# Last attention stage: the splitting of the row maxima and the gate's multiply on GpSimd, and the value matmuls of a key pair issued at one slot in eight

## The diff under test

The two folds' splits (four small operations on 32x128) leave VectorE for GpSimd; VectorE keeps the copy from PSUM. The gate leaves VectorE too, as two operations on GpSimd (multiply, then add). On TensorE both blocks of a key are applied at slot 3 of the eight, one after the other.

```diff
     def gpsimd(self, g):
+        def fold(b, half):
+            if b < NB:
+                g.wait_ge(self.mt_put, 2 * b + half + 1)
+                g.wait_ge(self.mx_out[1 - half], 16 * (b + half))
+                g.step(g.e.tensor_copy(mp[:, 0, :], mt[:, :]))
+                g.settle()
+                g.step(g.e.tensor_tensor(mt[:, :], mt[:, :], mp[:, 0, :], ALU.subtract))
+                g.settle()
+                g.step(g.e.tensor_copy(mp[:, 1, :], mt[:, :]))
+                g.settle()
+                g.e.tensor_tensor(mp[:, 2, :], mt[:, :], mp[:, 1, :], ALU.subtract).then_inc(self.mp_put, 1)
+
+        def gate(b):
+            if b < NB:
+                k = b % 2
+                g.wait_ge(self.tanh, b + 1)
+                g.e.tensor_tensor(self.F[:, :], self.F[:, :], self.G[:, k], ALU.mult).then_inc(self.tanh_g, 1)
+                g.wait_ge(self.tanh_g, b + 1)
+                g.e.tensor_tensor(self.G[:, k], self.F[:, :], self.G[:, k], ALU.add).then_inc(self.g_put, 1)
...
+        fold(0, 0)
         for b in range(NB + 1):
+            fold(b, 1)
             heads(b + 2, 0)
             first_part(b + 2, 0)
             other_parts(b + 2, 0)
...
             other_parts(b + 2, 1)
+            fold(b + 1, 0)
             values(b + 1)
+            gate(b)
...
     def tensor(self, pe):
...
-                if j == 3 and (b < NB or key == 0) and 8 * b + key:
-                    apply((8 * b + key - 1) // 8, (8 * b + key - 1) % 8, n)
+                if j == 3 and n == 0 and (b < NB or key == 0) and 8 * b + key:
+                    for half in range(2):
+                        apply((8 * b + key - 1) // 8, (8 * b + key - 1) % 8, half)
...
     def vector(self, v):
...
                 v.e.tensor_copy(mt[:, :], ps[0:32, 6, 0:128]).then_inc(self.mt_put, 1)
-                v.wait_ge(self.mt_put, f + 1)
-                v.wait_ge(self.mx_out[1 - half], 16 * (b + half))
-                v.step(v.e.tensor_copy(mp[:, 0, :], mt[:, :]))
-                v.settle()
-                v.step(v.e.tensor_tensor(mt[:, :], mt[:, :], mp[:, 0, :], ALU.subtract))
-                v.settle()
-                v.step(v.e.tensor_copy(mp[:, 1, :], mt[:, :]))
-                v.settle()
-                v.e.tensor_tensor(mp[:, 2, :], mt[:, :], mp[:, 1, :], ALU.subtract).then_inc(self.mp_put, 1)
...
-        def gate(b):
-            G = self.G[:, b % 2].rearrange("p c h -> p (c h)")
-            v.wait_ge(self.tanh, b + 1)
-            v.e.scalar_tensor_tensor(G, self.F[:, :].rearrange("p c h -> p (c h)"), 1.0, G, ALU.add,
-                                     ALU.mult).then_inc(self.g_put, 1)
...
-                if slot == 46:
-                    gate(b)
```

More of the change, by code:

```diff
@@ L1255, in __init__ @@
          self.exp, self.pv, self.oe, self.oe_read, self.on, self.roped, self.unturned, self.back, self.oc, self.f_put,
-         self.gated, self.x1_put, self.tanh, self.g_put) = (k.sem(f"full_{n}") for n in (
+         self.gated, self.x1_put, self.tanh, self.tanh_g, self.g_put) = (k.sem(f"full_{n}") for n in (
              "blanked", "va", "hm", "rotated", "added", "part0", "rest", "part1", "rested", "vm", "vb", "vput",
              "seen", "maxed", "foldt", "mt", "mp", "weighed", "exp", "pv", "oe", "oe_read", "on", "roped", "unturned",
-             "back", "oc", "f", "gated", "x1", "tanh", "g"))
+             "back", "oc", "f", "gated", "x1", "tanh", "tanh_g", "g"))
         def sb(name, shape, dt=F32):
@@ L1334, in gpsimd @@
     def gpsimd(self, g):
-        rot, part, m4 = self.rot, self.part, self.m4
+        rot, part, m4, mt, mp = self.rot, self.part, self.m4, self.mt, self.mp
         g.step(g.e.memset(self.VA[:, :, :], 0.0))
@@ L1624, in vector @@
     def vector(self, v):
-        ps, mx, mt, mp = self.k.ps, self.mx, self.mt, self.mp
+        ps, mx, mt = self.k.ps, self.mx, self.mt
         def blank(j):
```

## The program it belongs to

```python
xn = _layernorm(x, axis=-1)
s = _L1_attn_ref(xn, ...)        # 16 heads of 8 channels, 512 keys
g = _silu(_L1_ffn_ref(xn, ...))
x = x + s * g

# _L1_attn_ref
q = apply_rope(proj(Wq, bq), rope)
k = apply_rope(proj(Wk, bk), rope)
v = apply_rope(proj(Wv, bv), rope)
scores = jnp.einsum('bhqd,bhkd->bhqk', q, k) / math.sqrt(hd)
probs = jax.nn.softmax(scores, axis=-1)
out = jnp.einsum('bhqk,bhkd->bhqd', probs, v)
out = apply_rope(out, -rope)
return out.transpose(0, 2, 1, 3).reshape(B, N, DIM) @ Wo.T + bo
```

## The kernel as it stood

| what | value |
|---|---|
| time, median of 3 runs | 3196.48 us (3193.71 to 3199.73) |
| profiled execution, its time / its span | 3192.22 us / 3190.4 us |
| busy over the span | PE 88%, DVE 75%, ACT 56%, POOL 40% |
| stretch 2500.8 to 2556.8 us, one batch of the last stage | PE 54.48, DVE 49.06, ACT 39.14, POOL 17.22 us busy; granted clock 1.00 |
| the same stretch one and two batches later | PE 54.44 and 54.49, DVE 49.06 and 49.07 us busy |

### One profiled run, no edit

One profiled execution on the slowest core, in us unless ns is written; L12 is line 12 of the kernel. 1 busy time (PEld: TensorE's weight loads), 2 busy tenths in 40 slices (PEclk: granted clock), 3 DMA queues, 4 the chain that ended last, 5 costly groups with the idle time before them and its releaser, 6 DMA issues.

```text
span 3190.4 us, 55549 instructions
## 1 busy us (share of the span) xinstructions
PE 2816.7 (88%) x20718; PEld 1521.5 (48%) x20844; DVE 2405.2 (75%) x5151; ACT 1792.1 (56%) x4719; POOL 1271.7 (40%) x1196
## 2 busy tenths in 40 slices
PE   4868999997986999998894999996699999999998
PEld 3734666664432666665342566663133333333332
DVE  8547898974877889894685666653888888888883
ACT  3325776764323777675223666652166676776676
POOL 0018989882006989894001111111132323323222
PEclk8988999999998999999897999997699999999999
DMA  6620111111000111111001111101343433424320
GB/s 147 142 73 19 30 36 25 36 25 31 1 21 13 25 36 25 36 25 36 7 1 53 37 40 40 34 14 42 100 127 84 113 102 98 117 78 122 87 82 15
DMA packets 165820, 173.55 MB, mean 54 GB/s; under 512 B 22123, under 2 KB 153365, under 8 KB 161045
## 3 DMA queue, kind: packets, MB, share of 16 engines
q1 hardware_dynamic: 156958, 162.66, 19.4%
q10 hardware_dynamic: 8592, 7.31, 0.7%
HBM read 85.27 MB, written 55.31 MB: 44 GB/s over the span
## 4 chain that ended last, share of the span: by engine, by line
PE 74%; DVE 12%; ACT 6%; issue 3%; DMA 2%; POOL 1%; SPq 1%; POOLq 0%; ACTq 0%; DVEq 0%
PE ps L492 7%; PE ps L1471 7%; PE ps L104 7%; PE ps L1446 6%; PE ps L1461 6%; PE ps L526 4%; PE ps L512 4%; PE ps L544 3%; PE ps L504 3%; PE ps L755 3%; PE ps L483 3%; PE ps L761 3%; PE ps L767 3%; DVE h_mx L1651 2%; ACT l_pm L566 2%
## 5 line engine op out<-in xcount | busy, mean ns | idle before, releaser
L1651 DVE TENSOR_REDUCE h_mx<-ps 128x1 f32<-128x512 f32 x1024 | 646.1, 682 | 68.7 <-PE ps L1446 68.6
L1576 ACT ACTIVATE h_pt<-ps 128x512 f32<-128x512 f32 x1024 | 549.0, 601 | 219.7 <-PE ps L1461 218.2
L566 ACT ACTIVATE l_pm<-ps,l_nmx 128x128 f32<-128x128 f32 x1024 | 360.6, 379 | 206.2 <-DVE l_nmx L639 206.2
L1446 PE MATMUL ps<-h_ks,h_qs 96*128 96x512 bf16 x1024 | 397.4, 390 | 38.3 <-DMA h_ks<-in_ones 24.3
L1461 PE MATMUL ps<-h_qs,h_ks 96*128 96x512 bf16 x1024 | 386.8, 383 | 2.9 <-ACT h_pt L1576 2.6
L471 POOL TENSOR_TENSOR l_t<-l_t 128x1024 f32<-128x1024 f32 x128 | 302.5, 2363 | 58.9 <-DVE l_t L630 58.8
L492 PE MATMUL ps<-l_wq,R 128*128 128x512 f32 x512 | 262.1, 637 | 67.5 <-DVE l_t L630 43.2
L435 POOL TENSOR_TENSOR l_pm<-l_pm,l_rc 128x1024 f32<-128x1024 f32 x128 | 243.1, 1899 | 133.5 <-DVE l_rc L655 132.2
L1471 PE MATMUL ps<-h_pt,h_va 128*32 128x512 f32 x2048 | 272.4, 604 | 0.0
L464 POOL TENSOR_TENSOR l_t<-l_t,l_inv 128x1024 f32<-128x1024 f32 x128 | 243.7, 1904 | 0.0
L622 DVE TENSOR_TENSOR l_t<-ps,l_tc 128x512 f32<-128x512 f32 x256 | 171.6, 670 | 79.8 <-PE ps L492 79.0
(11 more groups left out here) (214 smaller groups left out, 5788.7 us busy)
## 6 DMA issues: line engine op xcount, KB each, us to landing
qk_scratch<-h_part SPq DMA_DIRECT2D x96, 384.0 KB, 3.5
h_qs<-qk_scratch SPq DMA_DIRECT2D x16, 1152.0 KB
h_ks<-qk_scratch SPq DMA_DIRECT2D x16, 1152.0 KB
c_w<-in_taps SPq DMA_DIRECT2D x16, 1024.0 KB, 7.6
l_vs<-l_vt SPq DMA_DIRECT2D x32, 512.0 KB, 5.7
l_vs<-l_vt SPq DMA_DIRECT2D x32, 384.0 KB, 3.7
a_xin<-in_x SPq DMA_DIRECT2D x16, 256.0 KB, 5.9
s_scratch<-m_s ACTq DMA_DIRECT2D x16, 256.0 KB, 6.1
```

The lines of the kernel that those rows point to most:

```text
L566: ins = a.e.activation(self.PM[:, k, w8, :], ps[:, 4 + half, 128 * (w8 % 4):128 * (w8 % 4) + 128], ACT.Exp, bias=self.nmx[:, k, w8:w8 + 1] ...
L1446: pe.e.matmul(ps[:, at % 3, :], QS[0:KR, k, h, 128 * qt:128 * qt + 128], KS[0:KR, k, h, :], start=True, stop=True).then_inc(self.seen, 1)
L1576: a.e.activation(self.PT[:, key % 2, j, n, :], ps[:, 3 + at % 3, :], ACT.Exp, scale=1.0 / math.sqrt(8.0)).then_inc(self.exp, 1)
L1651: v.e.tensor_reduce(mx[:, b % 2, u:u + 1], ps[:, at % 3, :], AX, ALU.max, negate=True).then_inc(self.maxed, 1)
```

## Measured

Slower: a run takes 0.69% more time than it did.

The kernel became slower: 3216.37 us, median of 6 runs (3209.0 to 3217.72), against 3193.52 us for 6 runs of the kernel before beside it. The ratio is 1.0069 with a 95% interval of 1.0052 to 1.0085. The profiled execution spans 3214.6 us (3190.4 us before), at a mean granted clock of 0.953 (0.955 before).

The account below looks back on a forecast made before the run. The prediction took TensorE's issue to bound most of a batch, VectorE after folds; 1.5 us from the moves plus 1.0 from the burst gave 2.5 us a batch, 40 us over 16 batches, hence 3156 us, range 3124 to 3190.

Parts of the forecast that it names:

- TensorE's issue sets the pace: Last stage, 56.0 us a batch: TensorE's issue bounds most of it, with value groups four slots apart standing 2.83 us apart.
- the size of the starving: At the end of a 2 us burst VectorE and ScalarE run dry for a moment, leaving 1.0 of 1.6 us a batch.
- The saving: On TensorE, two value groups back to back save a change between scores and values: 0.2 us a key, 1.6 a batch.
- the strongest way to a slower time: Bursts starve VectorE by over 0.4 us a key, 51 us against some 24 from folds: 3223 us; slower had chance 0.12.
- ScalarE was said to run dry too: At the burst's end ScalarE, like VectorE with three banks, runs dry for a moment and then sets the next scores' pace.
- less work on VectorE: Taking splits and gate from VectorE shortens the path only at the pile-ups after the folds, counted as 1.5 us a batch.
- the 3.7 us counted: Work leaving VectorE in a batch: two splits of 1.5 us and a gate of 0.69 us.
- GpSimd would do the splits in time: A split on mostly idle GpSimd takes about 2.4 us, its parts wanted some 3.5 us later, so nothing waits.

## Afterwards

### Why the prediction was wrong

**The cause.** The slowdown comes from issuing both value groups of a key at one slot, as a burst. That edit alone took the kernel before from 3194 to 3231.78 us; the moves to GpSimd alone took it to 3179.91 us. In both kernels with bursts TensorE is faster at the value matmuls, and its readers are starved. While TensorE is in a burst of 1.85 us it makes no scores. VectorE and ScalarE have at most three finished scores each to live on, then stand idle, and TensorE can't repay that after the burst, because it may again be only three scores ahead and so runs at the readers' pace. The timeline of the kernel after shows it from slot 11 to 19, a key in which VectorE has only maxima: it does eight of them in 4.87 us and runs out at 2544.86 us, 1.35 us into the next burst (2543.51 us); its next score comes at 2545.94 us. That is 1.08 us of waiting, 5.95 us in all; with the groups four slots apart it was twice 2.48 us of maxima and 0.35 us of waiting, 5.66 us.

TensorE isn't held up at the bursts themselves, though the value matmuls of the second block now come four slots sooner after their exponentials: over the last stage of the kernel after, its value matmuls have no idle time before them (busy us, mean ns, idle before).

```profile
L1496 PE MATMUL ps<-h_pt,h_va 128*32 128x512 f32 x2048 | 246.6, 598 | 0.0
```

That it is the readers, and not the burst by itself, was shown by halving the columns that both read: then the same burst made the kernel faster, 3158.46 against 3166.69 us with the groups four slots apart. And that the reserve of finished scores counts, not the length of the unbroken burst, was shown by putting one slot's scores between the two groups: that kernel took 3226.31 us, slower than the burst itself, with waits of 0.31 and 0.84 us on VectorE.

**Which reader.** Both, in different keys. In each slot a score for ScalarE and one for VectorE is made, and eight slots are a key. The table has the time from one key's value group (the burst, or the first of its two groups) to the next key's, over one batch, worked out from starts in the chains of waits; "moves alone" has the splits and the gate on GpSimd and the groups four slots apart; "light" means that 256 of 512 columns are read.

| from slot to slot | on ScalarE after the burst, besides exponentials | moves alone | whole change | whole change, maxima light | moves alone, both light | whole change, both light |
|---|---|---|---|---|---|---|
| 35 to 43 | copy | 7.12 | 7.32 | 7.32 | 7.08 | 6.93 |
| 43 to 51 | tanh | 5.66 | 5.95 | 5.94 | 5.66 | 5.41 |
| 51 to 59 | copy | 6.10 | 6.33 | 6.33 | 6.10 | 5.95 |
| 59 to 3 | none | 7.22 | 7.54 | 6.97 | 7.22 | 6.97 |
| 3 to 11 | copy, cast | 7.02 | 7.24 | 7.24 | 6.96 | 6.98 |
| 11 to 19 | none | 5.66 | 5.95 | 5.43 | 5.65 | 5.42 |
| 19 to 27 | two copies | 9.48 | 9.54 | 9.53 | 9.48 | 9.32 |
| 27 to 35 | two casts | 6.83 | 7.41 | 7.41 | 6.73 | 7.19 |
| sum | | 55.09 | 57.28 | 56.17 | 54.88 | 54.17 |

The burst costs something in every key, 2.19 us a batch, 35 us over 16 batches. With light maxima only the two keys without extra ScalarE work get shorter; the other six stay within 0.01 us. So VectorE sets two keys, and ScalarE by itself is enough to hold the other six. Whether VectorE by itself would hold some of the six too isn't shown, as no run lightened the exponentials alone; from slot 43 to 51 its eight maxima and wait make 5.95 us as well. The Trainium skill, in "PSUM — Partial Sum Buffer", section "Engine vs sequencer instructions", says that ScalarE's queue is strictly first in, first out. The trace agrees: in the kernel after, from slot 51 to 59, the copy of the value sums (0.62 us) stands between the fourth and the fifth exponential, and the fifth starts behind it. Before the change this copy waited for the group at slot 7, in a time when ScalarE had no score to read; after it the sums are ready early, and the copy falls into the time in which ScalarE is catching up. The groups of instructions over the last stage show it (busy us, mean ns, idle before), first of the kernel before, then of the kernel after:

```profile
L1582 ACT COPY h_oe<-ps 128x512 f32<-128x512 f32 x64 | 37.5, 586 | 42.8 <-PE ps L1471 42.7
```

```profile
L1608 ACT COPY h_oe<-ps 128x512 f32<-128x512 f32 x64 | 38.7, 605 | 1.1 <-PE ps L1496 1.1
```

The waits ahead of the copies went from 42.8 to 1.1 us, and those ahead of the exponentials from 219.7 to 293.4 us.

**Point by point.**

- The prediction held that TensorE's issue sets the pace in most of a batch, and counted a shorter value group as a gain. For groups four slots apart this was right: the 2.83 us for four slots stand in the trace, and with the splits and the gate on GpSimd, halving both readers' columns took a batch only from 55.09 to 54.88 us. It doesn't carry over to a burst. VectorE was busy for 2.48 of each 2.83 us, and TensorE's lead only just covered one group; with bursts the batch rose to 57.27 us, though the value matmuls were busy for 15.4 us of it instead of 17.1. The Trainium skill, in "Perfetto Trace Analysis", section "Identifying the Most-Contended Engine", says that the busy time of matmuls is no good measure of how close TensorE is to its limit. The trace agrees: PE is busy for 54.44 us of a batch before (97%) and for 55.22 us after (96%), with the same matmuls, though after the change its readers set the pace.
- The step that failed is the size of the starving. The prediction saw that a burst of 2 us is as long as three maxima, and took only 0.6 us a batch off a saving of 1.6, a net gain of 1.0. With full readers the burst cost 2.19 us a batch (55.09 to 57.28); with light ones it saved 0.71 (54.88 to 54.17). So the starving is worth some 2.9 us a batch. The three maxima aren't a full reserve when the burst starts, since the first is already under way, and after the burst a score for the exponentials comes first: VectorE ran out 1.35 us into the burst and waited 1.08 us in such a key, not for a moment.
- The saving was taken at 0.2 us a key, without a row for it. With light readers a key without other work went from 5.66 to 5.41 us, 0.25 us; over a batch 0.71 us are left of it.
- That bursts starve VectorE by over 0.4 us a key and nothing makes it up was named as the strongest way to a slower time, 3223 us, with a chance of 0.12 for slower. The mechanism is the one that was measured. That 3223 lies so near to 3216 us is in part luck: it set 51 us for the bursts against 24 us for the moves, and measured were some 35 us (0.27 us a key in the mean, 2.19 / 8) against 14.
- ScalarE was said to run dry too, but all was priced by VectorE's maxima, and ScalarE alone is enough to hold six of the eight keys.
- The moves were judged rightly in direction, and too well: 1.5 us a batch were counted for less work on VectorE, and 0.91 us were measured (56.00 to 55.09 us). Between the chains of the kernel before and of the moves alone, the gate gives 0.27 us (5.93 to 5.66 us from slot 43 to 51), the split after slot 35 gives 0.62 us (14.58 to 13.96 us from slot 27 to 43), and the split after slot 3 nothing (14.24 us from slot 59 to 11 in both). The work that left VectorE was also less than the 3.7 us counted, some 3.3 us: the split after slot 35 took 1.51 us in the kernel before (2554.07 to 2555.58 us), but the one after slot 3 only 1.09 us, as its first cast took 0.21 us and not 0.63:

```profile
2524.39 0.21 DVE L1662 CAST h_mp<-h_mt 32x128 bf16<-32x128 f32 x1
...
2525.20 0.28 DVE L1668 TENSOR_TENSOR h_mp<-h_mt,h_mp 32x128 bf16<-32x128 f32 x1
```

- That GpSimd would do the splits in time held: 1.62 us for one, where 2.4 us were estimated, with nothing seen waiting for them.

What wasn't tried is a burst with the copy of the value sums placed elsewhere on ScalarE, so how much of ScalarE's six keys is the copy's place alone is open.

### What to carry to other kernels

Before joining two pieces of a producer's work, compare the joined piece with what its readers have in reserve when it starts, that is finished tiles times the reader's time for one, less the one under way; here a lead of three tiles of 0.6 us bore 1.0 us of other work and didn't bear 1.85 us. Where the readers have little slack (here VectorE was busy for 2.48 of each 2.83 us), spreading the producer's other work evenly can be worth more than the issue time that joining it saves. And look at each reader's queue for work that used to hide in its waits: what comes early may land in the time when the reader has to catch up.

### What the runs showed of the hardware

- Sixteen matmul records of the value product, eight matmuls in four column groups, took 1.85 us in one piece against 1.00 us for eight records, so that the second group cost 0.85 us; a key that waits for nothing went from 5.66 to 5.41 us.
- On GpSimd a cast of 32x128 took 0.28 us and a subtraction 0.42 us; the four operations of a split took 1.62 us there, and on VectorE 1.51 us in one split of a batch and 1.09 us in the other. For these small chained operations the move made little difference. For the large ones it made more: each half of the gate took 1.27 us on GpSimd, where VectorE's single fused operation took 0.69 us. The Trainium skill, in "GPSIMD Engine Reference", section "3.1 Elementwise — side-by-side cycle accounting", has a two-input addition of 2048 elements 1.96 times as slow on GpSimd as on VectorE. By these rows it is 1.84 times for 512 elements, for a multiplication on GpSimd against a fused multiplication and addition on VectorE.
- The maxima on VectorE kept their time, 681 to 683 ns, whether GpSimd had 17.28 us of work in a batch or 22.50.
